# A fused two-layer transformer kernel, second layer: the first down product placed behind the next sequence's q and v products

## The chip, the cores and the metric

The kernel runs on one core of a Trainium2 chip. The metric is the time of one execution in microseconds (us) on the device. PE is the tensor engine (matmuls), PEld its weight loads, DVE the vector engine, ACT the scalar engine, POOL the GpSimd engine, SP the engine that issues all transfers here.

## What is computed

Two layers run one after the other over 64 sequences of 256 tokens, width 256, in fp32. The change touches the second layer alone. Cut to that layer:

```python
xq  = layer_norm(x, qn_w, qn_b);  ctx = layer_norm(context, cn_w, cn_b)     # x 256x256, context 120x256
q   = (xq @ q_w).reshape(B, N, 16, 16);  k, v = (ctx @ kv_w) in 16 heads of 16
attn = where(xa_mask, -max, q @ k^T * 16**-0.5);  attn = softmax(attn)
x   = x + (attn @ v) @ proj_w + proj_b
h   = layer_norm(x, n2_w, n2_b)
x   = x + gelu(h @ fc1_w + fc1_b) @ fc2_w + fc2_b                            # hidden width 1024
```

## The kernel before

The layer keeps two sequences in flight, in two slots with buffers of their own (a number 0 or 1 ends a buffer's name). Each engine's program is written out in full, with semaphores between the engines; every engine walks through the same list of steps and emits its part of each. So one list sets the order on PE, ACT, DVE, POOL and SP alike, and each engine works strictly in that order.

The steps of one sequence, and what each engine does for them:

- `("stats", ln)`, `("normal", ln)`: DVE takes mean and variance (L770 to L778), POOL takes the power -1/2 (L579), DVE normalises (L790). `("normal_t", ln)`: PE transposes the result (L940, L929 for the context).
- `("split", ...)`: ACT copies a product out of PSUM as a rounded high part (L625, with bias L632), DVE subtracts to get the low part (L802, L805). A product of two such numbers takes three matmuls for each tile (hi x hi, hi x lo, lo x hi), all on L906. `up` has a gelu instead: ACT applies it twice (L608 for the high part, L617 into a scratch buffer) and DVE subtracts (L800).
- `k`, `q`, `v`: the projections. SP moves the parts of k (L548, six transfers) and q (L536, six) into the layout that the scores need; q's first three belong to the heads of `t` = 0.
- `("max", "ca", t, n)`: PE makes scores (L984, mask L987), DVE takes their negated maxima (L823). `("c", ...)`: PE transposes the maxima (L1007), ACT stores them (L638).
- `("scores", "ca", g)`, g = 0 to 3: PE makes two banks of transposed scores (L1022, mask L1029), ACT takes the exponential of each (L661). `("weighted", "ca", g)`: PE multiplies by v (L1057, four column groups side by side). `heads`: ACT copies two groups' sums out (L668). `turned`: PE transposes them (L1067), DVE divides by the sums of exponentials (L828, L830).
- `o_t`, `("split", "o_t")`, `o_proj`: PE transposes the heads' outputs (L940), ACT and DVE split them (L625, L802), PE multiplies by the output weights; DVE adds the residual (L842).
- `("up", 0..3)` and `("down", 0..3)`: the two products of the feed-forward part, twelve matmuls each. `down` i needs the gelu of `up` i, adds into the slot's accumulation bank, and has no step on ACT or DVE until `down` 3, after which DVE adds the residual (L848).

Each slot has three PSUM banks in a ring for all products but `down` and `weighted`; a step waits until the bank that it takes has been read. ACT has to load a table (ACT_TABLE_LOAD) when it goes from exponentials to gelus and when it goes back.

A sequence's steps are cut in two: `phase1` (the rest of its attention, the output product, the second norm, up 0 and up 1) and `phase2` (down 0, up 2, down 1, up 3, down 2, down 3, woven together with the preparation of the slot's next sequence: its norms, k, q, v and first maxima). While one slot is in phase 2 (called A here), the other is in phase 1 (called B), and then they change roles: this is called a half-turn here. There are some 62 of them at a steady pace in the layer. `merge` makes one list of the two: `RUNS[1]` says how many steps of phase 2 come, then how many of phase 1, and so on. `woven` spreads the five early steps (four maxima and `c`) of the next sequence behind its blocks, evenly by number.

Of the kernel before, what the change touches and what calls it, by code (L numbers as in the profile page):

```python
# [64 lines left out]
def ring_before(n, total, size):  # L65

    if n >= size:
# [9 lines left out]
RUNS = [  # L77
# [3 lines left out]
]  # L81


# [50 lines left out]
def layer(nc, which, x_in, ctx_in, mask_in, x_out, weights, vectors):  # L134
# [8 lines left out]
    def max_jobs(a):  # L143
        return 6 if a == "sa" else 4
# [4 lines left out]
    def normalise(ln):  # L149
        return [("stats", ln), ("normal", ln), ("normal_t", ln), ("split", "normal_t", ln)]  # L150

    def projections(a):
        return [("k", a), ("split", "k", a), ("q", a), ("split", "q", a), ("v", a)]

    def attention(a):

        top = [[("max", a, t, n) for n in range(max_jobs(a))] for t in range(2)]
        score = [("scores", a, g) for g in range(GROUPS)]
        weighted = [("weighted", a, g) for g in range(GROUPS)]
        n = max_jobs(a) // 2  # L160
        steps = top[0] + [("c", a, 0)] + top[1][:n] + [score[0]] + top[1][n:] + [score[1], ("c", a, 1)]
        steps += [weighted[0], weighted[1], ("heads", a, 0), score[2], ("turned", a, 0), score[3], weighted[2], weighted[3],
                  ("heads", a, 1), ("turned", a, 1)]
        return steps

    def output(a):
        return [("o_t", a), ("split", "o_t", a), ("o_proj", a)]

    up = [[("up", i), ("split", "up", i)] for i in range(4)]
    down = [[("down", i)] for i in range(4)]  # L170
    a = attentions[0]
    early = [("max", a, 0, n) for n in range(max_jobs(a))] + [("c", a, 0)]
    late = [step for step in attention(a) if step not in early]

    def woven(blocks, between):

        out, at = [], 0
        for i, block in enumerate(blocks):
            upto = (i + 1) * len(between) // len(blocks)
            out += block + between[at:upto]  # L180
            at = upto
        return out

    if first:

        k_ca, q_ca, v_ca = (lambda p: (p[0:2], p[2:4], p[4:5]))(projections("ca"))
        next_norm = [("stats", "ln1"), ("normal", "ln1"), ("context",), ("normal_t", "ln1"), ("split", "context"),
                     ("split", "normal_t", "ln1")]
        next_qkv = projections("sa")
        phase1 = late + k_ca + output("sa")[:-1] + v_ca + output("sa")[-1:] + normalise("ln2") + q_ca  # L190
        ca = attention("ca")
        at = ca.index(("c", "ca", 1))
        phase2 = [("prefetch",)] + ca[:at] + next_norm + ca[at:] + next_qkv[:4] + output("ca") + next_qkv[4:] + \
            normalise("ln3") + [("bias", "ln3")] + \
            woven([up[0], up[1], down[0], up[2], down[1], up[3], down[2], down[3]], early)
    else:
        next_context, next_x = normalise("cn"), normalise("qn")
        next_norm = next_context + next_x
        next_qkv = projections("ca")
        phase1 = late + output("ca") + normalise("n2") + [("bias", "n2")] + up[0] + up[1]  # L200
        phase2 = [("prefetch",)] + next_context + [("mask",)] + next_x[:2] + next_qkv[:2] + next_x[2:] + down[0] + \
            next_qkv[2:4] + [("bias", "qn")] + next_qkv[4:] + woven([up[2], down[1], up[3], down[2], down[3]], early)
    prepare = next_norm + next_qkv + early + ([] if first else [("mask",), ("bias", "qn")])
    steps = phase1 + phase2
    both = merge(phase2, phase1, RUNS[which])
# [911 lines left out]
def program(nc, a):  # L1117
    x = a["x"].rearrange("b n d -> (b n) d")
    ctx = a["ctx_1024"].rearrange("b n d -> (b n) d")
    mask = a["mask_BxSxS2_bk0"].rearrange("b n d -> (b n) d")  # L1120
    out = a["out"].rearrange("b n d -> (b n) d")
    middle = nc.dram_tensor("middle", [BATCH * SEQ, D], F32).ap()
    l0, l1 = "L0_xattn_", "L1_xattn_"
    w0 = {f"{p}_{n}": a[f"{l0}{p}_w{n}"] for p in ("sa", "ca") for n in "qkvo"}
    w0.update(w1=a[l0 + "ffn_w1"], w2=a[l0 + "ffn_w2"])
    v0 = {f"{n}_{p}": a[f"{l0}{n}_{p}"] for n in ("ln1", "ln2", "ln3") for p in "gb"}
    v0.update(b1=a[l0 + "ffn_b1"], b2=a[l0 + "ffn_b2"])
    layer(nc, 0, x, ctx, None, middle, w0, v0)
    w1 = dict(ca_q=a[l1 + "q_w"], ca_k=a[l1 + "kv_w"][:, 0:D], ca_v=a[l1 + "kv_w"][:, D:2 * D],
              ca_o=a[l1 + "proj_w"], w1=a[l1 + "fc1_w"], w2=a[l1 + "fc2_w"])  # L1130
    v1 = {f"{n}_{p}": a[f"{l1}{n}_{'w' if p == 'g' else 'b'}"] for n in ("cn", "qn", "n2") for p in "gb"}
    v1.update(b1=a[l1 + "fc1_b"], b2=a[l1 + "fc2_b"], proj_b=a[l1 + "proj_b"])
    layer(nc, 1, middle, ctx, mask, out, w1, v1)
# [19 lines left out]
```

How the kernel before makes its waits and increments, by code:

```python
    def pass_over(self, engine, done, n):  # L58
        if done:
            engine.wait_ge(self.sem, self.step * done)
        engine.sem_inc(self.sem, self.step * n)
# [416 lines left out]
        @block.sync  # L479
        def _(sp):
            with nc.allow_non_contiguous_dma(reason="one value per partition, once"):
                for dst, src in vector_loads:
                    sp.dma_start(dst[:, :], src.rearrange("(k p) -> p k", p=P)).then_inc(vec_loaded, 16)
            for dst, src in row_loads:
                sp.dma_start(dst[:, :], src.rearrange("(a n) -> a n", a=1).to_broadcast([P, D]))\
                    .then_inc(vec_loaded, 16)
            for n, (_, src, *_) in enumerate(loads):
                if n >= STAGES:
                    sp.wait_ge(w_split, n - STAGES + 1)
                    if folds_before[n - STAGES + 1]:
                        sp.wait_ge(w_shift, folds_before[n - STAGES + 1])
                sp.dma_start(split[:, n % STAGES, :].rearrange("p (k n) -> p k n", k=src.shape[1]), src)\
                    .then_inc(w_loaded[n % STAGES], 16)
            sp.wait_ge(cleared, 1)
            sp.wait_ge(ones_set, 1)
            keys = SEQ if first else CTX
            for v in slots:
# [7 lines left out]
            def load(s, seq, *free):  # L506
# [1 line left out]
                token, row = seq.place(s) * SEQ, seq.place(s) * CTX  # L508
                for done, value in free:
                    sp.wait_ge(done.sem, value)
                sp.dma_start(v.xin[:, :, :], x_in[bass.ds(token, SEQ), :]
```

## Time and profile before

| | |
|---|---|
| time, median of 3 runs | 5549.19 us (5546.02 to 5550.2) |
| the profiled execution | 5546.99 us, span 5545.2 us |
| PE busy | 5152.1 us (93%) |
| PEld busy | 4654.6 us (84%) |
| DVE busy | 3291.9 us (59%) |
| ACT busy | 3246.6 us (59%) |
| POOL busy | 531.4 us (10%) |
| mean granted TensorE clock | 0.97 |

The second layer fills the span from about 3300 us on. Busy time of PE counts overlapping matmuls, so that the time between the starts of two blocks tells more than their durations. A row of the timeline gives start, duration (both us), engine, line, operation, tiles and count; `[idle before <-releaser]` is the time for which the engine stood still ahead of it and what let it go on. The text follows one half-turn, which runs from 4403.12 us to 4435.64 us.

### The profile page before, as it was taken

The numbers are of one execution on the slowest core, as the hardware profiler recorded it, in microseconds if no ns is written. First come the engines' busy times: TensorE is split into PE (matmuls) and PEld (weight loads), VectorE is DVE, ScalarE is ACT, GpSimd is POOL, SyncE is SP. The second block draws the span as 40 slices with busy tenths as digits, with TensorE's granted clock in tenths as the row PEclk, the third lists the DMA queues.
The fourth block names the chain that finished last, engine by engine and source line by source line (L and its number), as shares of the span: only waits on it lengthen the run. The fifth ranks groups of instructions, "written<-read, shape, count | busy, mean of one in ns | idle before, by whom it ended". The sixth has DMA issues, their size and how long they took to land. (4 is left out here: it accounts for less than half of the span.)

```text
span 5545.2 us, 112524 instructions
## 1 busy us (share of the span) xinstructions
PE 5152.1 (93%) x44572; PEld 4654.6 (84%) x44572; DVE 3291.9 (59%) x7521; ACT 3246.6 (59%) x6976; POOL 531.4 (10%) x588
## 2 busy tenths in 40 slices
PE   4999999999999999999999986999999999999998
PEld 3888888888888888888888875888888888888888
DVE  5666666666666666666666655555555555555554
ACT  1666566656665566556665652666666666666665
POOL 0000000000000000000000000111111111111111
PEclk7999999999999999999999997999999999999999
DMA  4444544454445444454444422222222222222221
GB/s 71 64 65 70 74 67 65 66 74 68 66 65 74 71 67 63 72 74 65 66 69 74 65 42 61 59 54 54 57 60 54 58 56 54 56 60 54 57 57 42
DMA packets 449108, 348.49 MB, mean 63 GB/s; under 512 B 164528, under 2 KB 447568, under 8 KB 448592
## 3 DMA queue, kind: packets, MB, share of 16 engines
q1 hardware_dynamic: 448592, 341.30, 37.3%
q8 instruction: 362, 5.93, 0.5%
q14 instruction: 154, 1.26, 0.1%
HBM read 59.00 MB, written 33.55 MB: 17 GB/s over the span
## 5 line engine op out<-in xcount | busy, mean ns | idle before, releaser
L823 DVE TENSOR_REDUCE L_neg<-L_ring 128x4 f32<-128x480 f32 (+2 forms) x1792 | 1112.3, 666 | 151.8 <-PE L_ring L984 94.1
L661 ACT ACTIVATE L_probs<-L_ring 120x512 f32<-120x512 f32 (+1 forms) x1792 | 965.5, 597 | 354.3 <-PE L_ring L1029 196.8
L608 ACT ACTIVATE L_big_hi<-L_ring,L_b 128x256 fp32r<-128x256 f32 x1024 | 432.4, 478 | 547.6 <-PE L_ring L906 533.8
L1022 PE MATMUL L_ring<-L_qs,L_ks 104*120 104x256 f32 (+1 forms) x3072 | 619.3, 301 | 121.0 <-DVE L_neg L823 110.9
L800 DVE TENSOR_TENSOR L_big_lo<-L_split,L_big_hi 128x512 fp32r<-128x512 f32 x512 | 354.7, 693 | 592.5 <-ACT L_split L617 591.6
L1022 PEld LDWEIGHTS L_ring<-L_qs,L_ks 104*120 104x120 f32 (+1 forms) x3072 | 472.6, 194 | 179.7 <-DVE L_neg L823 124.5
L638 ACT ACTIVATE L_qs<-L_ring 8x1024 fp32r<-8x1024 f32 x384 | 390.8, 1018 | 331.5 <-PE L_ring L1007 326.8
L906 PE MATMUL L_ring<-L_ht_hi,L_w_hi 128*128 128x256 f32 x2048 | 523.7, 289 | 0.9 <-ACT L_ht_hi L625 0.9
L906 PE MATMUL L_acc<-L_w_hi,L_big_hi 128*128 128x256 f32 x2048 | 516.4, 284 | 3.2 <-ACTq L62 2.1
L906 PE MATMUL L_acc<-L_w_lo,L_big_hi 128*128 128x256 f32 x2048 | 511.1, 282 | 0.0
L906 PE MATMUL L_ring<-L_ht_hi,L_w_lo 128*128 128x256 f32 x2048 | 506.9, 281 | 0.0
L1057 PE MATMUL L_acc<-L_probs,L_v 120*32 120x256 f32 (+2 forms) x8192 | 473.5, 360 | 0.6 <-ACT L_probs L661 0.6
L805 DVE SCALAR_TENSOR_TENSOR L_probs<-L_ring,L_qk_b,L_probs 128x256 fp32r<-128x256 f32 (+1 forms) x640 | 261.5, 450 | 346.6 <-ACT L_probs L632 342.3
L632 ACT ACTIVATE L_probs<-L_ring,L_qk_b 128x256 fp32r<-128x256 f32 (+1 forms) x640 | 255.8, 456 | 314.2 <-PE L_ring L906 314.2
L617 ACT ACTIVATE L_split<-L_ring,L_b 128x256 f32<-128x256 f32 x1024 | 430.2, 478 | 3.6
L579 POOL TENSOR_TENSOR L_ln_rstd<-L_ln_rstd,L_minus_half 128x2 f32<-128x2 f32 x192 | 133.8, 697 | 3043.0 <-DVE L_ln_rstd L778 2989.2
L984 PE MATMUL L_ring<-L_ks,L_qs 96*128 96x240 f32 x2048 | 409.5, 298 | 15.2 <-DMA L_qs<-L_probs 14.0
L906 PEld LDWEIGHTS L_acc<-L_w_hi,L_big_hi 128*128 128x128 f32 x2048 | 386.8, 189 | 10.3 <-issue 4.8
L906 PEld LDWEIGHTS L_ring<-L_ht_hi,L_w_hi 128*128 128x128 f32 x2048 | 387.9, 189 | 5.0 <-ACT L_ht_hi L625 1.7
L940 PE MATMUL L_ring<-L_ident,L_z 128*128 128x128 f32 x2048 | 318.9, 278 | 78.5 <-DVE L_z L790 75.6
L906 PEld LDWEIGHTS L_acc<-L_w_lo,L_big_hi 128*128 128x128 f32 x2048 | 385.7, 188 | 5.0
L906 PEld LDWEIGHTS L_ring<-L_ht_hi,L_w_lo 128*128 128x128 f32 x2048 | 389.1, 190 | 0.0
(197 smaller groups left out, 11579.0 us busy)
## 6 DMA issues: line engine op xcount, KB each, us to landing
L_qs<-L_probs SPq DMA_DIRECT2D x1152, 128.0 KB, 4.2
L_ks<-L_probs SPq DMA_DIRECT2D x384, 128.0 KB, 4.9
L_ks<-L_probs SPq DMA_DIRECT2D x768, 60.0 KB, 3.3
L_xin<-in_x SPq DMA_DIRECT2D x64, 256.0 KB, 3.1
middle<-L_x SPq DMA_DIRECT2D x64, 256.0 KB, 2.2
L_xin<-middle SPq DMA_DIRECT2D x64, 256.0 KB, 3.1
out<-L_x SPq DMA_DIRECT2D x64, 256.0 KB, 2.2
L_cin<-in_ctx SPq DMA_DIRECT2D x128, 120.0 KB, 3.0
```

The lines of the kernel that those rows point to most:

```text
L608: last = act.activation(hi[:, at], bank[:, at], ACT.Relu if first else ACT.Gelu, bias=b1[:, column:column + 1])
L617: last = act.activation(v.full[:, at], bank[:, at], ACT.Relu if first else ACT.Gelu, bias=b1[:, column:column + 1])
L638: act.activation(v.qs[rows, :, :].rearrange("p (r t) n -> p t r n", t=KT)[:, what[2], :, :], bank_of(v, what)[rows, 0:SEQ].rearrange("p (a ...
L661: act.activation(probs_of(v, (a, g))[0:rows, 512 * n:512 * n + 512], bank_of(v, (*what, n))[0:rows, :], ACT.Exp, scale=DK ** -0.5).then_in ...
L800: last = dve.tensor_tensor(lo, v.full, hi.bitcast(F32), ALU.subtract)
L805: last = dve.scalar_tensor_tensor(lo[:, at], bank_of(v, job)[:, at], qk_b[:, column:column + 1], hi[:, at].bitcast(F32), ALU.add, ALU.subt ...
L823: dve.tensor_reduce(out, scores, AX.X, ALU.max, negate=True).then_inc(v.maxed.sem, 1)
L906: last = pe.matmul(out, stationary, moving, start=start and n == 0, stop=stop and n == len(sums) - 1)
L940: last = pe.transpose(bank[:, (k * QT + u) * P:(k * QT + u + 1) * P], v.z[:, u, k * P:(k + 1) * P], ident[:, :])
L984: last = pe.matmul(halves[u], qs[:, pair, u * P:(u + 1) * P], ks[:, pair, :, 0:CTX], start=u == 0, stop=not masked and u == 1)
L1022: last = pe.matmul(two[:, i, :], ks[:, pair, e, 0:keys], qs[:, pair, :], start=i == 0, stop=first and a == "ca" and i == 1)
L1057: last = pe.matmul(out, v.v[0:keys, k, 4 * g + j, :], moving, start=k == 0, stop=k == 1 or a == "ca")
```

## The change

`down[0]` moves from ahead of the q product to behind the v product, as the first block of the woven part, which then has six blocks in place of five. `RUNS[1]` is a new table, whose numbers merge the two phases otherwise.

```diff
@@ RUNS[1]
-    [0, 1, 1, 2, 1, 3, 4, 1, 1, 2, 1, 1, 1, 1, 1, 2, 4, 1, 2, 2, 1, 1, 1, 4, 3, 1, 5, 1, 1, 1, 2, 5],
+    [0, 1, 1, 2, 1, 3, 4, 1, 1, 3, 3, 3, 1, 2, 2, 1, 2, 1, 2, 1, 1, 2, 2, 1, 2, 1, 5, 2, 1, 1, 1, 4],
@@ layer(), second layer
-        phase2 = [("prefetch",)] + next_context + [("mask",)] + next_x[:2] + next_qkv[:2] + next_x[2:] + down[0] + \
-            next_qkv[2:4] + [("bias", "qn")] + next_qkv[4:] + woven([up[2], down[1], up[3], down[2], down[3]], early)
+        phase2 = [("prefetch",)] + next_context + [("mask",)] + next_x[:2] + next_qkv[:2] + next_x[2:] + \
+            next_qkv[2:4] + [("bias", "qn")] + next_qkv[4:] + \
+            woven([down[0], up[2], down[1], up[3], down[2], down[3]], early)
```

No instruction is added or taken away. What moves is shown for one half-turn in which slot 0 is A and slot 1 is B; in the changed kernel each line number is one higher.

PE, from the transposes of A's normalised tokens (`normal_t qn`, tile `z0`) to B's output product. A product is shown by its last matmuls: `w2` is `down` 0, `ca_q` q, `L1057` weighted 2 and 3, `ca_v` v, `L1067` turned 1, `w1` `up` 2, `z1` `o_t`, `ca_o` `o_proj`. Before:

```order
L940 MATMUL L1_ring<-L1_ident,L1_z0 128x128 x4
...
L906 MATMUL L1_acc<-L1_w2_hi,L1_big_lo0 128x256 x4
...
L906 MATMUL L1_ring<-L1_nt_lo0,L1_ca_q_hi 128x256 x4
L1057 MATMUL L1_acc<-L1_probs1,L1_v1 32x256 x8
...
L906 MATMUL L1_ring<-L1_ca_v_hi,L1_ct_lo0 120x256 x2
L1067 MATMUL L1_ring<-L1_ident,L1_heads1 128x128 x4
...
L906 MATMUL L1_ring<-L1_ht_lo0,L1_w1_hi 128x256 x4
L940 MATMUL L1_ring<-L1_ident,L1_z1 128x128 x4
L906 MATMUL L1_ring<-L1_ca_o_hi,L1_big_hi1 128x256
```

The same place of the change:

```order
L941 MATMUL L1_ring<-L1_ident,L1_z0 128x128 x4
L1058 MATMUL L1_acc<-L1_probs1,L1_v1 32x256 x8
...
L907 MATMUL L1_ring<-L1_nt_lo0,L1_ca_q_hi 128x256 x4
L1068 MATMUL L1_ring<-L1_ident,L1_heads1 128x128 x4
...
L907 MATMUL L1_ring<-L1_ca_v_hi,L1_ct_lo0 120x256 x2
...
L907 MATMUL L1_acc<-L1_w2_hi,L1_big_lo0 128x256 x4
L941 MATMUL L1_ring<-L1_ident,L1_z1 128x128 x4
...
L907 MATMUL L1_ring<-L1_ht_lo0,L1_w1_hi 128x256 x4
L907 MATMUL L1_ring<-L1_ca_o_hi,L1_big_hi1 128x256
```

Weighted 2 and 3 now follow the transposes at once and stand ahead of q, turned 1 stands ahead of v, `down` 0 stands between v and `o_t`, and `up` 2 between `o_t` and the output product. Further on, `normal_t n2` changes places with the maxima step `max ca 0 3`; all other steps of PE stand where they stood.

ACT, from the first copy of B's heads to that of B's `o_t` (`L632` on 128x120 is k's high part, on 128x256 q's; `L661` the exponentials of scores 2 and 3). Before:

```order
L668 ACTIVATE L1_heads1<-L1_acc 128x512
L661 ACTIVATE L1_probs1<-L1_ring 120x512 x2
L632 ACTIVATE L1_probs0<-L1_ring,L1_qk_b 128x120 x2
L661 ACTIVATE L1_probs1<-L1_ring 120x512 x2
L625 ACTIVATE L1_nt_hi0<-L1_ring 128x256 x2
L632 ACTIVATE L1_probs0<-L1_ring,L1_qk_b 128x256 x2
L668 ACTIVATE L1_heads1<-L1_acc 128x512
```

The change:

```order
L669 ACTIVATE L1_heads1<-L1_acc 128x512
L633 ACTIVATE L1_probs0<-L1_ring,L1_qk_b 128x120 x2
L662 ACTIVATE L1_probs1<-L1_ring 120x512 x4
L626 ACTIVATE L1_nt_hi0<-L1_ring 128x256 x2
L669 ACTIVATE L1_heads1<-L1_acc 128x512
L633 ACTIVATE L1_probs0<-L1_ring,L1_qk_b 128x256 x2
```

k's high part now stands ahead of all four exponentials, and the second copy of the heads ahead of q's high part.

DVE, from the residual addition behind B's output product (`x1`) to the second norm of B. Before:

```order
L842 TENSOR_TENSOR L1_x1<-L1_ring,L1_res1 128x512
L770 BN_STATS L1_n2_stats1<-L1_x1 128x6 x2
L775 BN_AGGR L1_n2_mv1<-L1_n2_stats1 128x2 x2
L778 TENSOR_SCALAR L1_n2_rstd1<-L1_n2_mv1 128x2
L800 TENSOR_TENSOR L1_big_lo0<-L1_split,L1_big_hi0 128x512
L823 TENSOR_REDUCE L1_neg0<-L1_ring 128x2x2
L790 TENSOR_SCALAR L1_z1<-L1_x1,L1_n2_mv1,L1_n2_rstd1 128x256 x2
```

The change:

```order
L843 TENSOR_TENSOR L1_x1<-L1_ring,L1_res1 128x512
L801 TENSOR_TENSOR L1_big_lo0<-L1_split,L1_big_hi0 128x512
L824 TENSOR_REDUCE L1_neg0<-L1_ring 128x2x2
L771 BN_STATS L1_n2_stats1<-L1_x1 128x6 x2
L776 BN_AGGR L1_n2_mv1<-L1_n2_stats1 128x2 x2
L779 TENSOR_SCALAR L1_n2_rstd1<-L1_n2_mv1 128x2
L824 TENSOR_REDUCE L1_neg0<-L1_ring 128x2x2
L791 TENSOR_SCALAR L1_z1<-L1_x1,L1_n2_mv1,L1_n2_rstd1 128x256 x2
```

The low part of `up` 2 and the first maxima now stand ahead of the statistics of B's second norm. The rest of DVE's order, and all of POOL's and SP's, is as it was.

## Rows read from the trace of the kernel before

**Rows 1.** The page, busy time of each engine.

```profile
PE 5152.1 (93%) x44572; PEld 4654.6 (84%) x44572; DVE 3291.9 (59%) x7521; ACT 3246.6 (59%) x6976; POOL 531.4 (10%) x588
```

**Rows 2.** Busy time by stretch: us, busy of PE, PEld, DVE, ACT, POOL, then clock.

```profile
4403.12:4435.64 32.52, 30.13 (x263) 27.84 (x262) 18.68 (x45) 20.45 (x44) 4.91 (x5) 1.00 0.26 60
4435.64:4469.18 33.54, 31.31 (x263) 29.30 (x262) 18.82 (x45) 20.43 (x44) 4.91 (x5) 0.95 0.26 56
...
3440.00:5500.00 2060.00, 1920.10 (x16160) 1782.95 (x16160) 1159.72 (x2785) 1262.97 (x2658) 304.15 (x310) 0.96 0.26 56
4439.00:4442.50 3.50, 3.50 (x18) 3.50 (x19) 2.63 (x7) 1.10 (x2) 0.56 (x1) 0.54 0.00 0
```

**Rows 3.** Waits of PEld from 3440 to 5500 us: total us, times, longest.

```profile
PEld L_ring L1022 <- DVE L_neg L823: 120.5, 61, 2.0
...
PEld L_ring L906 <- ACT L_big_hi L625: 44.0, 62, 0.7
```

**Rows 4.** Timeline: o_t, its copy, o_proj, max ca 0 0, up 2's last gelus.

```profile
4421.97 0.60 PE L940 MATMUL L_ring<-L_ident,L_z 128*128 128x128 f32 x4
4422.61 0.66 ACT L625 ACTIVATE L_big_hi<-L_ring 128x256 fp32r<-128x256 f32 x2 [1.91 <-PE L_ring L940]
4423.04 0.19 PEld L906 LDWEIGHTS L_ring<-L_ca_o_hi,L_big_hi 128*128 128x128 f32 x1 [0.71 <-ACT L_big_hi L625]
...
4424.62 0.39 PE L984 MATMUL L_ring<-L_ks,L_qs 96*128 96x240 f32 x2
...
4425.31 0.84 ACT L617 ACTIVATE L_split<-L_ring,L_b 128x256 f32<-128x256 f32 x2
```

**Rows 5.** Timeline: k's last matmuls, scores 2 and 3, normal_t qn, down 0.

```profile
4411.86 0.61 PE L906 MATMUL L_ring<-L_ct_lo,L_ca_k_hi 128*128 128x120 f32 x4
...
4413.10 1.09 ACT L661 ACTIVATE L_probs<-L_ring 120x512 f32<-120x512 f32 x2 [1.19 <-PE L_ring L1029]
...
4414.07 0.62 ACT L632 ACTIVATE L_probs<-L_ring,L_qk_b 128x120 fp32r<-128x120 f32 x2
...
4414.58 1.09 ACT L661 ACTIVATE L_probs<-L_ring 120x512 f32<-120x512 f32 x2
...
4414.81 0.60 PE L940 MATMUL L_ring<-L_ident,L_z 128*128 128x128 f32 x4
...
4415.16 0.36 PE L906 MATMUL L_acc<-L_w_hi,L_big_hi 128*128 128x256 f32 x1
```

**Rows 6.** Timeline: weighted 2 and 3, v, q's parts on ACT and DVE, turned 1.

```profile
4418.19 1.07 PE L1057 MATMUL L_acc<-L_probs,L_v 120*32 120x256 f32 x16
4418.29 0.84 ACT L632 ACTIVATE L_probs<-L_ring,L_qk_b 128x256 fp32r<-128x256 f32 x2 [2.08 <-PE L_ring L906]
...
4419.17 0.88 DVE L805 SCALAR_TENSOR_TENSOR L_probs<-L_ring,L_qk_b,L_probs 128x256 fp32r<-128x256 f32 x2 [2.23 <-ACT L_probs L632]
...
4419.19 0.38 PE L906 MATMUL L_ring<-L_ca_v_hi,L_ct_hi 128*120 128x256 f32 x1
...
4420.75 0.26 DVE L828 RECIPROCAL L_rden<-L_ring 128x16 f32<-128x16 f32 x1 [0.71 <-PE L_ring L1067]
...
4421.04 0.42 DVE L830 TENSOR_TENSOR L_z<-L_ring,L_rden 128x256 f32<-128x256 f32 x1
```

**Rows 7.** The third q transfer: its issue on SP, and its us to landing.

```profile
4420.35 0.59 SPq L536 DMA_DIRECT2D L_qs<-L_probs  x1
...
L_qs<-L_probs SPq DMA_DIRECT2D x1, 128.0 KB, 3.5
```

**Rows 8.** Timeline: B's second norm. Last row: DVE's wait, 4000 to 4700 us.

```profile
4425.65 0.75 DVE L770 BATCH_NORM_STATS2 L_n_stats<-L_x 128x6 f32<-128x256 f32 x2
...
4427.08 1.07 POOL L579 TENSOR_TENSOR L_n_rstd<-L_n_rstd,L_minus_half 128x2 f32<-128x2 f32 x1 [12.04 <-DVE L_n_rstd L778]
...
4430.27 0.60 PE L940 MATMUL L_ring<-L_ident,L_z 128*128 128x128 f32 x4
...
DVE L_big_lo L800 <- ACT L_split L617: 85.5, 63, 2.5
```

## The prediction

> **What bounds the kernel now.** I read the page's busy times first, then the waits, then one half-turn in the timeline. PE is busy for 93% of the span, DVE and ACT for 59% each [rows 1]: PE is the engine to save on, and what counts is how long it stands between blocks. In the second layer each half-turn takes 32.52 us where the clock stays at its full 2.4 GHz, and 33.54 us where part of it is granted at 1.2 GHz (clock column 0.95 as a mean) [rows 2]. The mean of 0.96 over 2060 us is the mix of three slowed half-turns to each full one; so about 62 half-turns fit, at 33.3 us each.
>
> The waits of PEld name what is not covered [rows 3]. The largest, 61 times 2.0 us, is the wait of scores 0 for a bank that DVE has yet to read, 1.4 us into each half-turn, behind the gelus of up 0 and up 1. The next is 62 times 0.71 us: the output product waits for ACT's copy of the transposed heads. In the timeline `o_t` starts at 4421.97, ACT begins its copy at 4422.61 and the product starts only at 4423.04 [rows 4]. From `o_t` to the next block there are 1.07 us, where the same four transposes ahead of `down` 0 need 0.35 us (4414.81 to 4415.16) [rows 5]. That is 0.72 us without work, in every half-turn. PE has nothing in its order to put there.
>
> **What the change takes away.** `up` 2, twelve matmuls, now stands between `o_t` and the output product. A product of twelve takes 1.51 us (two of them, `down` 0 and q, fill 4415.16 to 4418.19 [rows 5, 6]). ACT needs 0.64 us from the start of `o_t` to its copy and 0.66 us for it [rows 4], 1.30 us in all, and `up` 2 would not end before 0.35 + 1.51 = 1.86 us. The wait is covered: -0.72 us.
>
> **What it may give back.** I follow PE through the new order, with the durations of the old.
>
> Up to `normal_t qn` PE does the same, at 4414.81. But ACT now makes k's high part ahead of all four exponentials. k's last matmuls start at 4411.86 and end 0.61 us later; ACT can read k at 4412.5 and needs 0.62 us, to 4413.15, where the exponentials began at 4413.10 [rows 5]. That is 0.05 us, and PE's scores 3 wait on these for their banks: `normal_t qn` starts at 4414.86.
>
> Weighted 2 and 3 used to start at 4418.19 [rows 6], 2.5 us after their last exponential was done (4414.58 + 1.09 = 4415.67 [rows 5]). They now start 0.35 to 0.45 us behind `normal_t qn`, at 4415.2 to 4415.3. The first half has its input, the second half must wait for 4415.67 plus some 0.05 us. The whole block keeps PE for 1.00 us (below), so the first half for 0.5 us at most; as the end of the block is partly idle, I estimate 0.3 us. That is a wait of up to 0.2 us; I take 0.15. The other ends: nothing, if the last exponential comes earlier now that k's part is out of its way, and 0.62 + 0.15 = 0.8 us, if k's part holds up the whole row of exponentials.
>
> From the start of the weighted block to the next product there are 1.00 us (4418.19 to 4419.19 [rows 6]), whatever product follows; so q starts at about 4416.45 and turned 1 at 4417.95. The heads' copy of ACT lies under q. ACT's part of q used to start 0.10 us behind the block that followed q, and DVE's part 0.98 us behind it, for 0.88 us [rows 6]: now at 4418.05 and 4418.93 to 4419.81. Only then does DVE turn to turned 1, which takes 4421.46 - 4420.75 = 0.71 us [rows 6]: z is there at about 4420.55. On PE the stretch from v over turned 1 and `up` 2 to `o_t` took 4421.97 - 4419.19 = 2.78 us [rows 4, 6]. The stretch from turned 1 over v and `down` 0 is made of like blocks, so `o_t` wants to start at 4420.73. No wait, but the margin is 0.2 us; I count 0.05 us. The ends: nothing, and 0.88 us, the whole of DVE's part of q.
>
> Then 0.35 + 1.51 us to the output product: 4422.6 against 4423.04, or 0.45 us saved; the terms say -0.72 + 0.05 + 0.15 + 0.05 = -0.47. I take **0.46 us for a half-turn**.
>
> **What is late next.** The first maxima step needs q's third transfer. It is issued at 4420.35 and lands 3.5 us later, at 4423.85; max ca 0 0 starts at 4424.62 [rows 4, 7], so 0.77 us are spare. q moves up by 0.24 us and the maxima by 0.46 us: 0.55 us are left. SP and POOL keep their order, and k's six transfers start earlier, out of the way of q's. Cost nothing; cover 0.55 us.
>
> B's second norm is the other chain. Its statistics stood right behind the residual addition; now the low part of `up` 2 and the maxima stand ahead of them on DVE. Now they wait for ACT's gelus, which end 3.54 us after the copy of `o_t` begins (4425.31 + 0.84 against 4422.61 [rows 4]). In the new order that copy begins 0.64 us, and max ca 0 0 starts 0.35 + 1.51 + 1.58 = 3.44 us, behind `o_t`, so the gelus end 0.74 us behind max ca 0 0. Counted from there on: the residual addition ends at 1.0 (the statistics stood at 4425.65, right behind it), the low part and the maxima, some 0.7 us each, at 2.4, statistics and power (4425.65 to 4428.15, 2.5 us [rows 8]) at 4.9, z at 5.3 and 5.7. `normal_t n2` stood at 4430.27 [rows 8], 5.65 us behind max ca 0 0, and now comes behind max ca 0 3, at 6.1. Cost nothing; cover 0.8 us for the first transpose, 0.4 us for the rest. The largest wait, of 2.0 us, is at a place where nothing of PE, ACT or DVE changed: it stays. The maxima keep their places between the blocks, though the blocks are now six: 5 x 1 / 6 rounds down to none behind `down` 0. Layer one is untouched.
>
> **The clock.** The slowed stretch costs 33.54 - 32.52 = 1.02 us and comes in three half-turns of four, right after the 2.0 us wait: at 4439.0 to 4442.5, 3.4 us into the half-turn, the clock column is 0.54 [rows 2, 3]. That wait stays as long as it is, so I leave the mix alone. If it went to one half or to all, that would be -16 or +16 us over 62 half-turns: this goes into the range.
>
> **Sum.** 62 x 0.46 = 28.5 us. The profiled execution took 5546.99 us, its span is 1.8 us less; 5547.0 - 28.5 = 5518.5, and the median stands 2.2 us above that execution: **5520.7 us**. Bounds: all 0.72 us kept, and the clock's 16 us with it, give 5549.2 - 44.6 - 16 = 5489; weighted at its far end (0.65 us more) gives 5549.2 - 28.5 + 40 = 5561.
>
> **Rivals.**
> - *Another wait takes the place of the old one.* Weighted 3 waits 0.5 us for its exponential, or `o_t` that much for DVE, and 0.0 to 0.15 us stay. For it: both margins are 0.2 us or less, where before they were over 1 us. Against it: ACT sat idle for 1.19 us ahead of the exponentials [rows 5], so k's part finds a gap. Time 5549.2 - 62 x 0.08 = 5544. Chance 0.13.
> - *All is covered.* Nothing is given back: 5549.2 - 62 x 0.72 = 5504.5. For it: the 0.15 and the 0.05 us are my estimates of margins that may be there. Chance 0.12.
> - *Slower: the second norm comes late.* Its statistics now stand behind a part that waits for ACT's gelu; DVE waited as long as 2.5 us for such gelus [rows 8]. If the chain is 2.0 us later than I count, PE waits 2.0 - 0.8 = 1.2 us at `normal_t n2`, and 62 x (1.2 - 0.46) = +46 us, 5595 us. It decides from 1.26 us of lateness on. Against it: ACT starts its table load earlier relative to the maxima, since `o_t` is copied 1.9 us ahead of the output product. Chance 0.08.
> - *The clock gains.* With one idle stretch less, the slowed stretches vanish too: 47 x 1.02 = 48 us on top, 5473 us. The rows speak against it, since the slowed stretch follows the 2.0 us wait, which stays. The Trainium skill, TensorE: Matmul & The Clock Gate (section Why this matters for your kernels), has it that idle gaps between bursts of matmuls are what brings the half clock back; by that rule each gap that is closed can only help. The trace agrees as to the 2.0 us gap; no row shows that the 0.71 us gap has a part in it. Chance 0.02.
> - The forecast has the rest, 0.65, with 5502 to 5536 as its own range.
>
> **The numbers.** A change of this kernel can be told from none at about 0.2%, 11 us. Faster by more than that: the forecast but for its far end (0.62), all covered and the clock (0.14): 0.76. Within: the exchanged wait and the forecast's end: 0.16. Slower: 0.08. The range takes in the forecast, the covered case and most of the exchanged wait: 5500 to 5547.
>
> **What would show it.** In the profile of the changed kernel: the wait of the output product for ACT's copy gone from PEld's waits (44.0 us before); a new one of weighted for L662, some 0.15 us each; half-turns of about 32.05 us at full clock; the 2.0 us wait of scores 0 still 61 times; PE idle at `o_t`, max ca 0 0 and `normal_t n2` near nothing. Wrong it would be if PE waited for L831 (z), for q's transfer or for L791, over 0.2 us each time, or if the clock column fell below 0.95.

## The result and the profile after

| | before | changed |
|---|---|---|
| time, median of 4 runs each | 5547.76 us (5546.02 to 5550.2) | 5499.24 us (5497.95 to 5502.72) |
| ratio, with 95% interval | | 0.9913 (0.9896 to 0.993) |
| the profiled execution | 5546.99 us, span 5545.2 us | 5497.95 us, span 5496.2 us |
| mean granted TensorE clock | 0.970 | 0.974 |
| half-turn at full clock | 32.52 us | 31.91 us |

The change takes off 48.5 us where 28.5 were forecast; the time lies 0.8 us below the range. The kernel before was measured again beside each group of experiments, with medians from 5549.1 to 5551.6 us: a difference between kernels of different groups (the result; e1 to e4; e5 to e8; e9 to e12; e13 to e15) is good to some 4 us, one within a group to 1 or 2. Stretches of the changed kernel, by the view of busy time by stretch (columns as in [rows 2]): a half-turn with no slowed stretch, two that follow each other in the middle of the layer, the second layer, and a slowed stretch:

```profile
3443.22:3475.13 31.91, 29.99 (x262) 27.68 (x262) 18.99 (x45) 20.62 (x44) 4.52 (x5) 1.00 0.25 59
4384.48:4416.93 32.45, 30.48 (x262) 27.82 (x261) 19.08 (x45) 20.70 (x45) 4.53 (x5) 0.98 0.23 58
4416.93:4449.38 32.45, 30.69 (x262) 28.61 (x262) 19.11 (x45) 20.58 (x43) 4.53 (x5) 0.97 0.27 58
3440.00:5450.00 2010.00, 1895.61 (x16175) 1753.70 (x16176) 1179.13 (x2789) 1276.38 (x2663) 280.81 (x310) 0.97 0.27 58
4446.80:4449.40 2.60, 2.60 (x17) 2.60 (x16) 1.93 (x5) 1.07 (x2) 0.56 (x1) 0.59 0.00 0
```

The reader is to see two things that differ from [rows 2]. At full clock a half-turn is 0.61 us shorter, not 0.46. And the half-turns in the middle lie at 0.97 and 0.98 where three of four lay at 0.95: there is less time at half clock. Counted in the traces' clock records from 3440 to 5450 us, there are 46 stretches at half clock in the kernel before and 31 in the changed one. The waits of PEld:

```profile
PEld L_ring L1023 <- DVE L_neg L824: 122.4, 62, 2.0
...
PEld L_ring L907 <- ACT L_nt_hi L626: 25.5, 62, 0.4
...
PEld L_acc L1058 <- ACT L_probs L662: 14.0, 63, 0.2
PEld L_ring L1008 <- DVE L_neg L824: 12.1, 59, 0.2
```

Against [rows 3]: the 44.0 us for ACT's copy of the transposed heads are gone, the 2.0 us wait of scores 0 is what it was, and two rows of 0.2 us stand out: the last exponential ahead of the weighted block (as forecast; 63 times, where the kernel before had it 14 times), and the maxima ahead of the step `c` (not forecast; new). The row with 0.4 us is the gap that follows a weighted block, whatever product comes behind it; the kernel before had it ahead of v.

The place of the change in the timeline. Transposes, weighted 2 and 3, q, and turned 1:

```profile
4422.40 0.60 PE L941 MATMUL L_ring<-L_ident,L_z 128*128 128x128 f32 x4
4422.93 0.16 PEld L1058 LDWEIGHTS L_acc<-L_probs,L_v 120*32 120x32 f32 x8 [0.17 <-issue]
...
4423.31 0.20 PEld L1058 LDWEIGHTS L_acc<-L_probs,L_v 120*32 120x32 f32 x8 [0.23 <-ACT L_probs L662]
...
4423.93 0.38 PE L907 MATMUL L_ring<-L_nt_hi,L_ca_q_hi 128*128 128x256 f32 x1
...
4425.45 0.60 PE L1068 MATMUL L_ring<-L_ident,L_heads 128*128 128x128 f32 x4
```

And z on DVE, `o_t`, `up` 2, ACT's copy, the output product and the first maxima:

```profile
4427.60 0.42 DVE L831 TENSOR_TENSOR L_z<-L_ring,L_rden 128x256 f32<-128x256 f32 x1
...
4428.15 0.60 PE L941 MATMUL L_ring<-L_ident,L_z 128*128 128x128 f32 x4
4428.50 0.36 PE L907 MATMUL L_ring<-L_ht_hi,L_w_hi 128*128 128x256 f32 x1
...
4428.78 0.66 ACT L626 ACTIVATE L_big_hi<-L_ring 128x256 fp32r<-128x256 f32 x2 [1.49 <-PE L_ring L941]
...
4429.99 0.28 PE L907 MATMUL L_ring<-L_ca_o_hi,L_big_hi 128*128 128x256 f32 x1
...
4431.42 0.39 PE L985 MATMUL L_ring<-L_ks,L_qs 96*128 96x240 f32 x2
```

The copy runs beside `up` 2 and the output product starts without a wait. z ends at 4428.02 and `o_t` starts at 4428.15: covered, by 0.13 us. From the transposes to the first maxima step there are 9.02 us (4431.42 - 4422.40), where the kernel before took 9.81 (4424.62 - 4414.81 [rows 4, 5]).

The new wait of `c` begins with POOL. POOL's addition, DVE's low part of `up` 3 and the step `c`, one half-turn earlier:

```profile
4404.61 1.29 POOL L588 TENSOR_TENSOR L_x<-L_x,L_b 128x512 f32<-128x512 f32 x1 [0.85 <-DVE L_z L791]
...
4405.08 1.37 DVE L801 TENSOR_TENSOR L_big_lo<-L_split,L_big_hi 128x512 fp32r<-128x512 f32 x1 [0.55 <-ACT L_split L618]
...
4407.63 0.18 PEld L1008 LDWEIGHTS L_ring<-L_ident,L_neg 128*104 128x104 f32 x2 [0.24 <-DVE L_neg L824]
```

### The profile page after: what moved, and what is told of

Same layout as the page of the kernel before. It is cut to its first block and busy times, and to the rows that moved or that the text cites. A ratio compares the mean times of both kernels' runs of the same rounds, so it can differ in the third digit from the quotient of the medians.

```text
span 5496.2 us, 112524 instructions
## 1 busy us (share of the span) xinstructions
PE 5125.2 (93%) x44572; PEld 4623.3 (84%) x44572; DVE 3310.8 (60%) x7521; ACT 3256.4 (59%) x6976; POOL 507.4 (9%) x588
## 5 line engine op out<-in xcount | busy, mean ns | idle before, releaser
L801 DVE TENSOR_TENSOR L_big_lo<-L_split,L_big_hi 128x512 fp32r<-128x512 f32 x512 | 395.3, 772 | 579.3 <-ACT L_split L618 578.4
```

Source lines behind the costliest of these rows:

```text
L801: last = dve.tensor_tensor(lo, v.full, hi.bitcast(F32), ALU.subtract)
```

## The experiments

### Clock and order apart: e1, e2, e5, e6

The theory: part of the gain is order, part is less time at half clock. Both kernels were run with the 2.0 us wait of scores 0 filled, so that neither slows down. In e1 (before) and e2 (changed) the matmuls of scores 0's first bank are issued four times over:

```diff
+                            for _ in range(4 if masked and g == 0 and n == 0 else 1):
                                 for i in range(2):
                                     pair, e = head_place(4 * g + 2 * n + i)
                                     last = pe.matmul(two[:, i, :], ks[:, pair, e, 0:keys], qs[:, pair, :],
```

> The order of before; PE makes the first bank of scores 0 four times over (12 further matmuls, 1.4 us, same result), in the 2.0 us wait that heads each half-turn. Theory C (the changed kernel gained 0.6 us of order in each half-turn and some 15 us because 15 fewer half-turns have a slowed stretch, and that stretch is the answer to the 2.0 us wait): the slowed stretches go, 46 x 1.02 = 47 us less, about 5501 us, clock column 1.00 in the second layer. Theory O (all 48 us came from the order, the clock has nothing to do with the wait): 5548 us, or somewhat more.

> The same filling on the changed kernel. Theory C: 31 slowed stretches go, 31 x 1.02 = 32 us less, about 5467 us, and the difference to the filled kernel of before is what the order alone gives, 62 x 0.55 to 0.61 = 34 to 38 us. Theory O: 5499 us, and a difference of 48 us between the two filled kernels.

Measured: e1 5533.63 us, ratio 0.9972 (0.996 to 0.9983); e2 5502.98 us, 0.9916 (0.9901 to 0.9931). The clock of the whole is 0.984 in both, so that no slowed stretch is left in the second layer, yet e2 is no faster than the changed kernel. The waits of e1 tell why:

```profile
PEld L_ring L984 <- ACT L_probs L661: 37.4, 61, 0.8
PEld L_ring L1023 <- DVE L_neg L823: 32.7, 61, 0.6
```

ACT reads the first bank only when all four rounds are done, so its table load and exponentials come late and PE waits for them 0.8 us further on. The filling must not be what another engine waits for. In e5 (changed) and e6 (before) twelve matmuls that nobody reads therefore stand between the two banks, and write into the slot's accumulation bank, which is free there:

```diff
+                        if masked and g == 0 and n == 0:
+                            take_sum(v, seq, ("heads", a, 0))
+                            for _ in range(12):
+                                pe.matmul(v.acc[:, 0:2 * CTX], ident_r[:, :],
+                                          v.mask[:, 0:1, :].to_broadcast([P, 2, CTX]), start=True, stop=True)
```

> The changed kernel; in the 2.0 us wait PE makes 12 matmuls that nobody reads, into the slot's accumulation bank, which is free there (the four-fold product of the first experiments held up the exponentials, these hold up nothing). Theory C: the half-turn stays at the 31.9 us that it has at full clock and no stretch is slowed: 61 x (32.47 - 31.9) = 35 us less, 5465 us. If the clock has no part: 5500 us.

> The same 12 matmuls in the kernel of before. Theory C: half-turns of 32.52 us throughout, 61 x (33.32 - 32.52) = 49 us less, 5500 us; and the difference to the changed kernel with the same matmuls, some 35 us, is what the order alone gives. If the order alone gave all of the 49 us: a difference of 49 us.

Measured: e5 **5466.19 us**, ratio 0.9845 (0.9831 to 0.986), 33.0 us less than the changed kernel; e6 5500.66 us, 0.9908 (0.9893 to 0.9923), 47.1 us less than before (both against the medians of the result). One half-turn of e5 and one of e6, and then e5's wait at scores 0:

```profile
4401.72:4433.64 31.92, 31.35 (x273) 29.05 (x273) 19.02 (x45) 20.64 (x44) 4.54 (x5) 1.00 0.28 58
```

```profile
4387.73:4420.28 32.55, 31.49 (x273) 29.17 (x273) 18.67 (x45) 20.45 (x44) 4.92 (x5) 1.00 0.23 58
```

```profile
PEld L_ring L1023 <- DVE L_neg L824: 38.9, 64, 0.6
```

The half-turns are as long as the unslowed ones without the filling, and all are at full clock. So the matmuls cost nothing where they stand, and the two differences split the result: e6 less e5 is 34.5 us, the **order**; 47.1 less 33.0 is 14.1 us, the **clock**; together the 48.5 us. (Both parts come from differences within a group.) That the slowed stretch needs the 2.0 us wait is shown; the prediction took that from the place of the stretch alone.

### What in the order gains: e10, e15, e11, e12

All four have the unread matmuls of e5, so that the clock has no part in them. e10 puts `up` 2 ahead of `o_t` again and leaves the rest of the change; e15 starts from e6 and moves `o_t` and its copy ahead of `up` 2, and nothing else; e11 puts `down` 0 ahead of q; e12 puts k's high part on ACT behind the first pair of exponentials again. The rows of `RUNS[1]` (e5's first, then e10, e11, e12; e11 also writes `+ down[0] + ` ahead of `next_qkv[2:4]` and `[]` for it in `woven`), and below them that of e15 against the kernel before:

```diff
-    [0, 1, 1, 2, 1, 3, 4, 1, 1, 3, 3, 3, 1, 2, 2, 1, 2, 1, 2, 1, 1, 2, 2, 1, 2, 1, 5, 2, 1, 1, 1, 4],
+    [0, 1, 1, 2, 1, 3, 4, 1, 1, 3, 3, 3, 1, 2, 2, 1, 2, 1, 3, 3, 2, 1, 2, 1, 5, 2, 1, 1, 1, 4],
+    [0, 1, 1, 2, 1, 3, 4, 1, 1, 3, 3, 3, 1, 2, 3, 1, 2, 1, 1, 1, 1, 2, 2, 1, 2, 1, 5, 2, 1, 1, 1, 4],
+    [0, 1, 1, 2, 1, 3, 4, 1, 1, 3, 2, 1, 1, 2, 1, 2, 2, 1, 2, 1, 2, 1, 1, 2, 2, 1, 2, 1, 5, 2, 1, 1, 1, 4],
...
-    [0, 1, 1, 2, 1, 3, 4, 1, 1, 2, 1, 1, 1, 1, 1, 2, 4, 1, 2, 2, 1, 1, 1, 4, 3, 1, 5, 1, 1, 1, 2, 5],
+    [0, 1, 1, 2, 1, 3, 4, 1, 1, 2, 1, 1, 1, 1, 1, 2, 4, 1, 2, 2, 1, 3, 1, 2, 3, 1, 5, 1, 1, 1, 2, 5],
```

> e5 with up 2 ahead of o_t again, so that the output product directly follows the transposes it depends on; all else as in e5. This measures the one term that was to be removed, with no slowed stretch in play. By the prediction's term, 0.71 us in each half-turn: 5466.2 + 62 x 0.71 = 5510 us. If what the change removed there was larger (the output product also took 1.58 us in the kernel before and 1.43 us in the changed one), 0.86 us: 5519.5 us. Rival: the wait was worth less than it looked, because the maxima or the banks behind it catch up: below 5500 us. PEld should wait for ACT's copy (L626) some 0.7 us behind o_t, 62 times.

Measured: 5499.40 us, ratio 0.9909 (0.9894 to 0.9924), 33.2 us above e5: less than either size expected. In its waits of PEld

```profile
PEld L_ring L907 <- ACT L_big_hi L626: 44.0, 62, 0.7
```

is back, but the wait of `c` for the maxima (L1008) is gone. A half-turn of e10 takes 32.52 us on the mean, 0.59 more than one of e5 (31.93): the wait (0.72) and the slower output product (1.58 for 1.43 us) return, 0.2 us of the other wait and 0.08 us of `up` 2 leave. 61 of them are 36 us, 3 more than measured; the trace of e10 reaches the second layer's pace 2.7 us earlier than that of e5. And e10 stands at 5499.4, e6 at 5500.7: all of the change but the place of `up` 2 brings nothing.

> e6 (the order before, with the unread matmuls) with one pair of steps changed: B's o_t and its copy ahead of up 2; down 0, weighted 2 and 3, turned 1 and k's part stay where the kernel before has them. If the swap at o_t alone carries the gain, it gives e5's time, 5466 us, or 5467. If down 0 behind v is needed so that z is there for an early o_t: o_t could start at 4420.46 in the times of [rows 4] less 1.51 us, z ends at 4421.46, so PE waits 1.0 us there in place of 0.71 us at the output product: 5500.7 + 62 x 0.29 = 5519 us, and PEld waits for L830.

Measured: 5512.25 us, ratio 0.9932 (0.9915 to 0.9948), 11.6 us **slower** than e6; the second case gave 5519. The wait for ACT's copy is gone, and in its place stands

```profile
PEld L_ring L940 <- DVE L_z L830: 63.9, 61, 1.0
```

So the swap at `o_t` loses by itself, the rest of the change brings nothing by itself, and the two together bring 34.5 us. What the rest is needed for is seen here: it brings z nearer, which is 1.0 us late in e15 and 0.13 us early in the changed kernel.

> e5 with down 0 ahead of q and behind weighted 2 and 3; all else as in e5. It tells how near the wait for z is. In the changed kernel z ends at 4428.02 and o_t starts at 4428.15. If z binds as the prediction had it (margin 0.1 to 0.2 us), a q that is 1.5 us later makes o_t wait 1.3 to 1.4 us: 5466.2 + 62 x 1.35 = 5550 us, and PEld waits for L831. If the margin is larger, since z's two halves can be made ahead of q's low part, the time stays within 15 us of 5466 us. By the first, moving down 0 behind v is what pays for the rest of the change.

Measured: 5547.77 us, ratio 0.9998 (0.9989 to 1.0007), 81.6 us above e5; PEld waits for z:

```profile
PEld L_ring L941 <- DVE L_z L831: 84.9, 60, 1.4
```

The first theory holds, and with it the margin of 0.1 to 0.2 us: DVE makes q's low part ahead of z, so every 0.1 us by which q comes later is lost at `o_t`. `down` 0 behind v is the move that pays for the others.

> e5 with k's high part on ACT behind the exponentials of scores 2 again, as in the kernel before; PE and DVE keep e5's order. The prediction charged 0.05 us in each half-turn for k's part ahead of the exponentials, so this would give back 3 us: 5463 us. If ACT was idle there anyway, no change: 5466 us. If weighted 2 and 3 are bound by the last exponential, as PEld's waits for L662 (0.2 us) say, and k's part then stands ahead of that one, 0.4 to 0.6 us are lost in each half-turn: 5491 to 5503 us.

Measured: 5480.39 us, ratio 0.9875 (0.9859 to 0.9892), 14.2 us above e5. None of the three had it. PE waits for something else, not in all half-turns; below it the transfers of k and q in SP's queue in one of e12's half-turns:

```profile
PEld L_ring L985 <- DMA L_qs<-L_probs: 20.9, 33, 1.3
```

```profile
4348.00 4.68 SPq L549 DMA_DIRECT2D L_ks<-L_probs  x6
4352.72 3.83 SPq L537 DMA_DIRECT2D L_qs<-L_probs  x6
```

In the queue of e5 the same two rows leave 1.6 us between them:

```profile
4405.52 3.85 SPq L549 DMA_DIRECT2D L_ks<-L_probs  x6
4410.94 3.80 SPq L537 DMA_DIRECT2D L_qs<-L_probs  x6
```

SP issues one transfer after another, some 0.6 us each. In e12 k's six end at 4352.68 and q's begin at 4352.72: q stands behind k in the queue, and the first maxima wait for q. k's high part ahead of the exponentials, which the prediction charged with 0.05 us, is not a cost but what keeps q's transfers in time.

### The waits given back: e8, e9, e4, e7

e8 moves the statistics of B's second norm ahead of DVE's low part of `up` 2 again; e9 is e8 with the unread matmuls of e5. e4 puts weighted 2 and 3 behind q again, with turned 1 directly behind them; e7 puts v between them. Again `RUNS[1]`, the changed kernel's first, then e8 (and e9), e4, e7:

```diff
-    [0, 1, 1, 2, 1, 3, 4, 1, 1, 3, 3, 3, 1, 2, 2, 1, 2, 1, 2, 1, 1, 2, 2, 1, 2, 1, 5, 2, 1, 1, 1, 4],
+    [0, 1, 1, 2, 1, 3, 4, 1, 1, 3, 3, 3, 1, 2, 2, 1, 2, 1, 2, 1, 1, 3, 4, 1, 5, 2, 1, 1, 1, 4],
+    [0, 1, 1, 2, 1, 3, 4, 1, 1, 3, 3, 3, 3, 3, 2, 1, 2, 1, 1, 2, 2, 1, 2, 1, 5, 2, 1, 1, 1, 4],
+    [0, 1, 1, 2, 1, 3, 4, 1, 1, 3, 3, 3, 3, 3, 3, 1, 1, 1, 1, 2, 2, 1, 2, 1, 5, 2, 1, 1, 1, 4],
```

> The changed kernel with the statistics of B's second norm ahead of up 2's low part on DVE again. In the changed kernel c ca 0 waits 0.2 us, behind a low part of up 3 that took DVE 1.37 us in place of 0.69 while POOL added the bias. If POOL's addition is what slows it, and it no longer meets it here: that wait goes, the half-turn at full clock is 0.2 us shorter (31.7 us), and the time falls by 12 us to 5488 us if the share of slowed half-turns stays at one half, and by less the more of them there are. If the wait has another cause: no change, 5500 us.

Measured: 5480.45 us, ratio 0.9873 (0.9858 to 0.9888), 18.8 us less than the changed kernel, clock 0.976. That is 7 us below the first case, which had the slowed half-turns stay as many or grow; there are 27 of them, for 31. The wait of `c` is gone from PEld's waits. With the norm earlier, POOL's addition begins sooner and DVE's low part, which starts 0.42 us behind the last matmuls of `down` 2 in both kernels, meets less of it and is done 0.24 us sooner (timeline of e8):

```profile
4393.58 1.28 POOL L588 TENSOR_TENSOR L_x<-L_x,L_b 128x512 f32<-128x512 f32 x1 [1.30 <-DVE L_z L791]
...
4394.29 1.13 DVE L801 TENSOR_TENSOR L_big_lo<-L_split,L_big_hi 128x512 fp32r<-128x512 f32 x1 [0.79 <-ACT L_split L618]
```

> The changed kernel with the twelve unread matmuls of e5 AND the statistics of B's second norm ahead of the low part of up 2 as in e8. e5 has half-turns of 31.93 us with no slowed stretch; the half-turns of e8 without a slowed stretch take 31.7. If the two remedies touch different things (the clock; the meeting of POOL's addition with DVE's low part), they add: 5466.2 - 62 x 0.22 = 5452 us. If e8 gained only by moving the slowed stretches, nothing is left to gain here: 5466 us.

Measured: **5453.42 us**, ratio 0.9826 (0.9811 to 0.984), the fastest of all here; half-turns of 31.7 us at full clock:

```profile
4364.44:4396.12 31.68, 31.10 (x273) 28.95 (x273) 18.75 (x45) 20.64 (x44) 4.93 (x5) 1.00 0.25 59
4396.12:4427.87 31.75, 31.18 (x273) 29.06 (x274) 18.73 (x45) 20.64 (x44) 4.91 (x5) 1.00 0.28 59
```

It is 12.8 us under e5, as the first case has it: what the two remedies take from a half-turn adds. The 18.8 us of e8 do not add in full, since some of them were clock.

> The changed kernel with weighted 2 and 3 behind q again (down 0 stays behind v). If their new place is what covers ACT's high part of the normalised tokens, q now waits for it: 4415.67 + 0.35 us against 4415.16 in the half-turn of before, 0.8 to 0.9 us in each half-turn, less 0.1 to 0.2 us that weighted costs behind transposes: 62 x 0.7 = 43 us, with the clock's 15 us up to 5557 us. If their place does not matter: 5499 us.

Measured: 5600.62 us, ratio 1.0091 (1.0076 to 1.0106). PEld's waits of e4:

```profile
PEld L_ring L1068 <- ACT L_heads L669: 70.7, 59, 1.2
PEld L_ring L907 <- ACT L_nt_hi L626: 48.4, 59, 0.8
```

The forecast was 5557 us at most. This kernel adds a wait of its own, turned 1 directly behind the block whose sums ACT has yet to copy (1.2 us), so that it does not price the place of the weighted block alone. The wait for ACT's copy of the normalised tokens (L626) is there, as the first case has it.

> Weighted 2 and 3 behind q again, this time with v ahead of turned 1, so that the heads' copy on ACT stays covered (in the first form turned 1 waited 1.2 us for it). If weighted's place covers the high part of the normalised tokens: q waits 0.8 us, less some 0.2 us that weighted costs behind transposes, 62 x 0.6 = 37 us: 5537 us, up to 15 us more by the clock. If it covers nothing: 5500 us.

Measured: 5600.81 us, ratio 1.0089 (1.0072 to 1.0106), some 50 us above the forecast. v now covers the copy, but of e7's waits

```profile
PEld L_ring L907 <- ACT L_nt_hi L626: 48.4, 59, 0.8
...
PEld L_ring L941 <- DVE L_z L831: 17.6, 59, 0.3
```

the first stays: q directly behind the transposes has to wait for their copy on ACT. It is the wait that was taken from `o_t`, put at `normal_t`. The weighted block between the two covers it in the changed kernel, and `down` 0 covered it in the kernel before. From `normal_t qn` to the first maxima e7 takes 10.26 us (4436.82 to 4447.08), 1.24 more than the changed kernel, 77 us in 62 half-turns; the other 24 us come with a lower clock, 0.968 against 0.974, and 52 slowed stretches for 31.

### Why there is less time at half clock: e3, e13, e14

Here the changed kernel is made longer by transposes that write a tile of `normal_t qn` again before the true one: one more in e3, five in e13, ten in e14.

```diff
+                            for _ in range(2 if what == ("normal_t", "qn") and u == 0 and k == 0 else 1):
+                                last = pe.transpose(bank[:, (k * QT + u) * P:(k * QT + u + 1) * P],
+                                                    v.z[:, u, k * P:(k + 1) * P], ident[:, :])
```

(2 in e3; 6 in e13, 11 in e14.)

> The changed kernel with one further transpose on PE in each half-turn (normal_t qn, the first one twice), 0.12 us, where PE has no spare time. Theory C, with the share of slowed half-turns set by the half-turn's own length: 0.12 x 62 = 7 us, and the share moves away from one half towards the three quarters of before, up to 15 us more: 5514 to 5522 us. Theory O: 7 us and no more, 5506 us.

Measured: 5509.11 us, ratio 0.9928 (0.9913 to 0.9942), 9.9 us above the changed kernel, between the two forecasts: some 7 for the work and 3 for three more slowed stretches (34; clock 0.973). The 3 us are no more than groups differ by, so that e3 alone decides nothing.

> The changed kernel with five extra transposes (0.12 us each, into the first tile of normal_t qn, which is then written again as before), so that a half-turn at full clock is as long as in the kernel before (31.91 + 0.60 = 32.5 us), while PE has no wait at the output product. If the share of slowed time hangs on the length of the half-turn, it goes back to that of the kernel before (mean clock of the whole 0.970, 2.6 us at half clock in each half-turn): 5499.2 + 62 x (0.60 + 0.26) = 5552 us. If it was the closed wait that lowered it, the share stays (clock 0.974, 1.7 us): 5499.2 + 62 x 0.60 = 5536 us.

> The same with ten extra transposes: 33.1 us for a half-turn at full clock, about the length of e7 without its slowed stretch. If the share goes by length, it is that of e7 (clock 0.968, 3.0 us in each half-turn): 5499.2 + 62 x (1.20 + 0.39) = 5598 us. If it goes by the waits, 5499.2 + 62 x 1.20 = 5574 us and clock 0.974.

Measured: e13 5546.82 us, ratio 0.9993 (0.9984 to 1.0002); e14 5592.56 us, 1.0078 (1.0063 to 1.0093). The views of spans and clocks of the kernel before, the changed one, e13 and e14:

```profile
core 0: 5545.2 us, clock 0.970
```

```profile
core 0: 5496.2 us, clock 0.974
```

```profile
core 0: 5545.3 us, clock 0.970
```

```profile
core 0: 5590.4 us, clock 0.967
```

A half-turn of e13 and one of the changed kernel, both without a slowed stretch:

```profile
3535.53:3567.96 32.43, 30.50 (x268) 28.21 (x267) 18.95 (x45) 20.72 (x44) 4.53 (x5) 1.00 0.28 59
```

```profile
3533.80:3565.67 31.87, 29.93 (x263) 27.59 (x262) 18.98 (x45) 20.61 (x44) 4.54 (x5) 1.00 0.28 59
```

e13 has the order and the waits of the changed kernel and nearly the length of the kernel before (32.5 us), and it has the clock of the kernel before, and its span too. So in this order, with PE's waits where they are, the time at half clock follows the **length of the half-turn**: 31, 34, 45 and 55 slowed stretches in the changed kernel, e3, e13 and e14. That the wait at the output product is closed does not lower it by itself. By the clock, e13 has (0.030 x 5545 - 0.026 x 5496) x 2 = 47 us more at half clock than the changed kernel. The time alone lies between the theories: 5536 by the wait, 11 us too little, and 5552 by the length, 5 too much. But the transposes cost less than the 0.60 us that both had put down: 0.56 us by the two rows above. So of the 47.6 us above the changed kernel 35 are work (62 x 0.56) and 13 the clock, and 14 further slowed stretches at 1.02 us each are 14 us.

The length is not all, however, as e4 and e7 show. They take the same time, 34.1 us for a half-turn on the mean, and differ in the clock (their views of spans and clocks, e4 first):

```profile
core 0: 5598.3 us, clock 0.974
```

```profile
core 0: 5596.3 us, clock 0.968
```

e4 has 31 slowed stretches, as many as the changed kernel at 32.5 us; e7 has 52. e4 has a wait of 1.2 us at turned 1 that e7 lacks. So the order, too, has a part in how often the clock falls; what in it, and why the length counts, is not shown by any run, and no half-turn under 31.7 us was tried with the wait open.

## Why the time lay below the forecast

The direction, the mechanism and the largest term were right. The time is 21.5 us under the forecast: 6 us by the terms of the order, 14.1 us by the clock, and 1.4 us because the median of before was 5547.8 in the result and 5549.2 in the forecast. In the order of the prediction, for a half-turn at full clock:

| term | forecast | measured |
|---|---|---|
| wait of the output product removed | -0.72 | -0.72 (1.07 us behind `o_t`, now 1.84 with `up` 2's 1.49 in it) |
| the output product itself | 0 | -0.15 (1.58 us to the maxima, now 1.43) |
| k's high part on ACT | +0.05 | 0; without it +0.23 (e12) |
| wait inside the weighted block | +0.15 | 0.23 long, but 0 on the path |
| entry into the weighted block | 0 | +0.18 (0.53 us behind the transposes, `down` 0 stood at 0.35) |
| `o_t` waits for z | +0.05 | 0, margin 0.13 |
| other products | 0 | -0.10 |
| maxima late at `c` | 0 | +0.18 to +0.24 |
| sum | -0.47 | -0.61 |

**The give-back was sized at 0.25 us and came to some 0.1 us, out of other parts.** The three waits that the prediction named cost nothing. The one inside the weighted block was forecast at the right size and is in the profile (14.0 us), yet from the block's first matmul to the next product there is 1.00 us with the wait and without it (4422.93 to 4423.93; 4418.19 to 4419.19 [rows 6]): it lies in time that the block leaves idle anyway. What was not in the sum went both ways. PEld stands 0.17 us ahead of the block where it follows transposes. The products are a little shorter by what follows them: `down` 0 took 1.52 us ahead of q (4415.16 to 4416.68) and takes 1.44 ahead of transposes. And `c` waits for maxima, since DVE's low part meets POOL's addition. -0.72 - 0.15 + 0.18 - 0.10 + 0.19 is -0.60. In the 61 half-turns from the layer's first v product to its last this is 37.0 us (1985.0 us in e6, 1948.0 in e5). The end of the layer, where the last sequences run out, gives some back: from the last v product, whose bias matmul starts at 5484.78 in the kernel before and at 5433.28 in the changed one, to the end of the span there are 60.4 us before and 62.9 us with the change (60.5 and 63.1 in e6 and e5). The prediction had no term for these 2.5 us, and no run shows what makes them. All in all the order brings 34.5 us (e6 less e5), not 28.5: 6 us of the miss.

**The clock was left alone and brought 14 us.** This is the step that failed: "That wait stays as long as it is, so I leave the mix alone." The wait did stay (2.0 us, 62 times), it is needed for the slowed stretch (e5, e6), but it does not set how often the stretch comes. What the runs show in its place: 31 slowed stretches for 46, since the half-turn got shorter (e3, e13, e14). The prediction had -16 us as a bound and gave its rival of the clock 0.02. 14.1 us of the miss are here; with the mix left alone the time would have been about 5513, inside the range. The prediction's own bounds, 5489 to 5561, held the measured time; the range that it then stated, 5500 to 5547, left out that a small give-back and a gain of the clock could come together.

**Late next.** The second norm came as worked out: `normal_t n2` stands at 4437.53, 6.11 us behind the first maxima (forecast 6.1), without a wait. q's transfers kept their cover in all but 3 half-turns, but for a reason that the prediction named in half a sentence only, k's transfers being out of the way (e12). POOL was costed at nothing since its order stays; what counted was when its addition runs.

**The rivals.** An exchanged wait did not come at either place that it named (a small one came at `c`); e15 and e11 show what it would have been, 1.0 or 1.4 us for z. That all is covered (5504.5 us) is nearest to the measured time, but for other reasons than it had. The clock rival was right in that the clock gains, and took all for a part. The prediction cited the Trainium skill there, TensorE: Matmul & The Clock Gate (section Why this matters for your kernels), for idle gaps between bursts of matmuls bringing the half clock back, and drew from it that each closed gap can only help. e5 and e6 agree as to the 2.0 us gap, 33 and 47 us; for the 0.71 us gap no help is seen, as e13 has it closed and the clock of the kernel before.

## What to carry to other kernels

A wait behind a short step is closed by putting an independent block between the step and its user, and that works only if the step's own input is early enough: move the cover forward and the input's chain with it, or the wait comes back one step earlier (e15, +12 us alone; with the rest, -34). Where a wait at a fixed place can't be closed and the clock falls behind it, matmuls that nobody reads and nobody waits for can be worth as much as a reordering (47 us on the kernel before, where the change brought 48.5, and 33 us on top of the change), but they must not stand ahead of a bank that another engine is to read (e2). When a change alters the length or the order of a periodic loop whose clock falls in only some rounds, the mix of rounds is itself a term of the sum.

## What the runs showed of the hardware

- **DVE beside POOL.** DVE's low part (128x512, two inputs) takes 0.69 us, and took 1.37 us at 4405.08, while POOL's addition ran from 4404.61 to 4405.90; beside the last 0.57 us of such an addition it took 1.13 us (e8). It grew by 0.68 and 0.44 us where 0.82 and 0.57 us of the addition were left, and not at all where 0.11 us were left (4430.18 in the kernel before, 0.69 us). In the kernel before it never took over 0.694 us. The Trainium skill, SBUF — State Buffer (section SBUF: two separate sides), has it that a DVE operation with two SBUF inputs and a GpSimd one that reads SBUF exclude each other for the whole instruction; the trace agrees up to 0.14 us.
- **The clock.** Twelve matmuls in a 2.0 us wait, which leave 0.6 us of it, keep the granted clock at full speed in every half-turn of the steady part (e5, e6, e9). With the wait open, the mean clock goes from 0.970 to 0.974 when the half-turn shrinks by 0.6 us, and back when it is stretched by as much; but at one mean length of 34.1 us it is 0.974 in one order (e4) and 0.968 in another (e7).
- **A gap behind a column-grouped block.** After weighted 2 and 3 the next product's weights load 0.41 us late whatever they wait for, and the block hides a wait of 0.23 us within itself.
